# Denominators and shift rows turned by small DMAs, queries ahead of their step's scores, FFN weights converted by ScalarE, value biases in four quarters

**Profile.** The page is one execution under the profiler, slowest core; times in us unless marked ns, Lnnn a source line. Parts: engine busy times, 40 slices in busy tenths (PEclk is TensorE's granted clock), DMA queues, the critical chain, the costliest instruction groups (busy, mean ns, idle before and its releaser), DMA issues.

```text
span 113.4 us, 2407 instructions; the slowest of 8 cores (112.8 to 113.4 us)
## 1 busy us (share of the span) xinstructions
PE 103.7 (91%) x915; PEld 76.0 (67%) x915; DVE 68.1 (60%) x159; ACT 56.3 (50%) x86; POOL 74.0 (65%) x87
## 2 busy tenths in 40 slices
PE   6959999999979999999999999999999899996930
PEld 2414556859965887687788768778886787762920
DVE  5104698569299669578867956885682020865442
ACT  3245493750771486278148627814842864921400
POOL 2217459459999589949958994995899699202020
PEclk9999999999999999999999999999999999999999
DMA  2899500100000000000000000000000000000001
GB/s 62 167 333 301 205 0 6 30 0 0 0 0 6 0 0 6 3 0 0 9 3 0 0 0 0 6 0 0 0 6 0 0 0 6 0 0 0 0 3 46
DMA packets 1951, 3.39 MB, mean 30 GB/s; under 512 B 241, under 2 KB 979, under 8 KB 1940
## 3 DMA queue, kind: packets, MB, share of 16 engines
q1 hardware_dynamic: 1752, 2.94, 8.7%
q10 hardware_dynamic: 188, 0.30, 1.0%
HBM read 2.88 MB, written 0.13 MB: 27 GB/s over the span
## 4 chain that ended last, share of the span: by engine, by line
PE 76%; issue 8%; DVE 7%; DMA 5%; POOLq 1%; POOL 1%; ACT 0%; SPq 0%; DVEq 0%
PE mscore L694 15%; PE score L727 14%; PE ctx_ps L736 13%; PE score L728 12%; DMA xT_sb<-in_xT 5%; DVE mx_part L451 4%; PE misc L783 3%; PE score L634 3%; PE ctx_ps L743 3%; PE misc L788 2%; PE ctx_ps L668 2%; PE ctx_ps L656 2%; PE misc L641 2%; DVE wffn L554 1%; PE score L648 1%
## 5 line engine op out<-in xcount | busy, mean ns | idle before, releaser
L451 DVE TENSOR_REDUCE mx_part<-mscore 128x1 f32<-128x512 f32 x64 | 41.2, 686 | 18.1 <-PE mscore L694 17.8
L323 POOL TENSOR_TENSOR p_half<-p_f 128x512 f32<-128x512 f32 x30 | 38.4, 1279 | 9.1 <-ACT p_f L422 9.0
L422 ACT ACTIVATE p_f<-score 128x1024 f32<-128x1024 f32 x32 | 32.3, 1025 | 11.1 <-PE score L728 10.9
L727 PE MATMUL score<-q_hl,k_hi 128*128 128x256 f32 x128 | 33.5, 294 | 0.4 <-ACT q_hm L397 0.4
L728 PE MATMUL score<-q_hm,k_lo 65*128 65x256 f32 x128 | 32.2, 284 | 0.0
L727 PEld LDWEIGHTS score<-q_hl,k_hi 128*128 128x128 f32 x128 | 24.3, 190 | 3.4 <-ACT q_hm L397 2.2
L694 PE MATMUL mscore<-k_hi,q_hh 128*128 128x512 f32 x64 | 24.4, 438 | 1.3 <-DVE mx_part L451 0.7
L728 PEld LDWEIGHTS score<-q_hm,k_lo 65*128 65x128 f32 x128 | 24.4, 191 | 0.7
L332 POOL TENSOR_TENSOR p_fold<-p_half 128x256 f32<-128x256 f32 x30 | 22.4, 747 | 2.4
L694 PEld LDWEIGHTS mscore<-k_hi,q_hh 128*128 128x128 f32 x64 | 11.0, 189 | 8.9 <-issue 8.0
L736 PE MATMUL ctx_ps<-p_f,vals 128*32 128x256 f32 x256 | 15.5, 382 | 0.0
(11 more groups left out here) (118 smaller groups left out, 111.6 us busy)
## 6 DMA issues: line engine op xcount, KB each, us to landing
xT_sb<-in_xT SPq DMA_DIRECT2D x4, 256.0 KB, 6.1
vw_sb<-in_vw SPq DMA_DIRECT2D x1, 708.0 KB, 8.3
wint<-in_ffw SPq DMA_DIRECT2D x1, 576.0 KB, 9.8
qw_sb<-in_qw ACTq DMA_DIRECT2D x1, 264.0 KB, 3.4
resid<-in_x SPq DMA_DIRECT2D x1, 128.0 KB, 8.9
out<-resid SPq DMA_DIRECT2D x2, 64.0 KB, 1.6
wq_parts<-wq_lo SPq DMA_DIRECT2D x1, 82.5 KB
latw_sb<-in_latw SPq DMA_DIRECT2D x1, 81.5 KB, 3.0
```

The lines of the kernel that those rows point to most:

```text
L323: nc.gpsimd.tensor_tensor(p_half[g % 4][:, :], p_f[g % NP][:, 0:2 * T], p_f[g % NP][:, 2 * T:4 * T], ALU.add).then_inc(half_ok, 1)
L422: nc.scalar.activation(p_f[g % NP][:, :], score[g % 2][:, :], ACT.Exp, scale=SCALE).then_inc(pf_ok, 1)
L451: nc.vector.reduce_max(mx_part[:, hd * TT + t, c:c + 1], bank(4 + n % 2), AX.X).then_inc(piece_max, 1)
L727: nc.tensor.matmul(o, k_hi2[:, kt], q_hl[:, head_cols(hd)], start=True, stop=False)
```

**Starting point.**

| what | value |
|---|---|
| median of 3 runs (lowest, highest) | 115.19 us (114.85, 115.19) |
| profiled execution | 115.21 us; span of its slowest core 113.4 us |
| granted TensorE clock of the eight cores | 0.988 to 1.0 |
| busy: PE, DVE, ACT, POOL | 91%, 60%, 50%, 65% |
| chain that ended last: PE, issue, DVE, DMA | 76%, 8%, 7%, 5% |
| GpSimd per step: halving L323, folding L332 | 1279 ns, 747 ns |
| ScalarE idle before its 7 context copies (L402) | 19.8 us in all |
| output DMA, 64 KB, from issue to landing | 1.6 us |

**Reference program.**

```python
# D_MODEL, N_HEADS, D_K, D_C, D_HR = 128, 8, 128, 32, 32; 2048 tokens
c_q, c_kv = h_t @ W_DQ + b_DQ, h_t @ W_DKV + b_DKV
q = concat(c_q @ W_UQ + b_UQ, c_q @ W_QR + b_QR)        # per head, 160 wide
k = concat(c_kv @ W_UK + b_UK, h_t @ W_KR + b_KR)       # the last 32 shared by the heads
v = c_kv @ W_UV + b_UV
attn = softmax(q @ k.T / sqrt(160))
x = layernorm(h_t + concat_heads(attn @ v) @ W_O + b_O)
h = silu(x @ (w_gate / 127).T) * (x @ (w_up / 127).T)
out = layernorm(x + h @ (w_down / 127).T)
```

**Change tried.** Denominators: the sums over the keys now accumulate in the last 32 partitions of `ctx_ps`, one round of the contraction beside three value tiles; two small DMAs per head turn one partition of the copied sums into columns of `den` (heads 0 to 6; head 7 keeps matmuls, on one partition). Shift rows of heads 1 to 7 are written by two small DMAs per head in place of `rows` and its copy. The queries of head + 3 move from behind the next step's scores to ahead of them. The conversion of the FFN weights and of their high parts moves from VectorE to ScalarE, at later steps. The bias row is summed by eight matmuls in four quarters and spread by one, and the residual takes it on VectorE in place of GpSimd.

```diff
 def sums_ps(hd):
-    return bank(5)[:, 0:T] if hd == HEADS - 1 else ctx_ps[:, T:2 * T]
+    return (bank(5)[:, 0:T] if hd == HEADS - 1 else ctx_ps[:, T:2 * T])[SUM:P, :]    # SUM = P - R
 # sync engine
+    def shift_row(hd):
+        sp.wait_ge(shift_ok, (hd + 1) * TT)
+        for t in range(TT):
+            n = hd * TT + t
+            sp.dma_start(q_hm[FEAT:FEAT + 1, n * P:(n + 1) * P].bitcast(F32),
+                         shift[:, n:n + 1].bitcast(F32)).then_inc(row_dma[hd % 2], 16)
+    def sums(hd):
+        sp.wait_ge(ctx_ok, hd + 1)
+        for t in range(TT):
+            n = hd * TT + t
+            sp.dma_start(den[:, n:n + 1], ctx_sb[SUM:SUM + 1, hd, T + t * P:T + (t + 1) * P]).then_inc(den_in[hd % 2], 16)
+    shift_row(1)
+    for hd in range(1, HEADS):
+        if hd + 1 < HEADS:
+            shift_row(hd + 1)
+        sums(hd - 1)
 # ScalarE, after the exponential of step g
+    if g == WFFN_AT:                      # STEPS + 1; before: QUERY_STEP, on VectorE
+        act.wait_ge(in_ffn, 16)
+        nc.scalar.mul(wffn[:, :], wint[:, :], WSCALE).then_inc(wffn_ok, 1)
+    if g == WHI_AT:                       # 2 * STEPS + 1; before: 2 * STEPS + ROW_STEP, on VectorE
+        act.wait_ge(wffn_ok, 1)
+        nc.scalar.copy(wffn_hi[:, :], wffn[:, 0:2 * H]).then_inc(wffn_hi_ok, 1)
-    if s == ROW_STEP and hd + 1 < HEADS:
-        shift_row(hd + 1)
 # VectorE
-    nc.vector.reciprocal(rden[:, head_tiles(hd)], misc[:, :].rearrange("p (t c) -> p t c", t=TT)[:, :, D]).then_inc(den_ok, 2)
+    dve.wait_ge(den_in[hd % 2], (hd // 2 + 1) * TT * 16)
+    nc.vector.reciprocal(rden[:, head_tiles(hd)], den[:, head_tiles(hd)]).then_inc(den_ok, 2)
 # TensorE
+    def output_bias():
+        for n in range(HEADS):
+            q = slice((n % VG) * R, (n % VG + 1) * R)
+            last = nc.tensor.matmul(bias_out[q, :], bv_sb[:, n:n + 1].to_broadcast([P, R]), wo_sb[:, n, :],
+                                    start=(n < VG), stop=(n >= VG), skip_group_check=True)
+        last.then_inc(bias_ps, 1)
+    def spread_bias():
+        pe.wait_ge(bias_ok, 1)
+        nc.tensor.matmul(bias_out, per_row[:, :].to_broadcast([P, P]), bias_sb[:, :], start=True, stop=True).then_inc(bias_ps, 1)
 def scores(g):
-    pe.wait_ge(row_in, hd + 1)
+    if hd: pe.wait_ge(row_dma[hd % 2], (hd + 1) // 2 * TT * 16)
+    else: pe.wait_ge(row_in, 1)
 def contract(hd):
-    for s in range(STEPS):
-        for a in range(A):
-            last = keys_times_values(hd * STEPS + s, a)
-    last.then_inc(pv_ok, 1)
-    pe.wait_ge(fold_ok, (hd + 1) * STEPS)
-    for s in range(STEPS):
-        last = sum_of(hd * STEPS + s)
+    pe.wait_ge(fold_ok, hd * STEPS + 2)
+    for r in range(ROUNDS):               # 5
+        for q in range(VG - 1):
+            last = keys_times_values(hd, r * (VG - 1) + q)
+        if r == 0:
+            last = keys_times_values(hd, KT - 1)
+        if r == ROUNDS - 1:
+            last.then_inc(pv_ok, 1)
+        if r:
+            if r > 2:
+                pe.wait_ge(fold_ok, hd * STEPS + r)
+            last = sum_of(hd * STEPS + r - 1)
 def project_context(hd):
-    for t in range(TT):
-        nc.tensor.matmul(outp(hd, t)[:, D:OC], ctx_sb[:, hd, T + t * P:T + (t + 1) * P], per_row[:, :], ...)
+        for t in range(TT):               # head 7 only
+            nc.tensor.matmul(outp(hd, t)[:, D:OC], ctx_sb[SUM:SUM + 1, hd, T + t * P:T + (t + 1) * P], ones[SUM:SUM + 1, 0:1], ...)
 # TensorE's loop over the steps g
-    if s == ROW_STEP and hd + 1 < HEADS:
-        ...
-        rows(hd + 1)
+    if queries_in(g) is not None:
+        ...
+        queries(queries_in(g))
     if g == 1:
-        output_bias(range(5))
+        output_bias()
     ...
     if g and g + 1 < NG:
         scores(g + 1)
-    if queries_in(g) is not None:
-        pe.wait_ge(row_in, hd + 2)
-        ...
-        queries(queries_in(g))
-    if g == 2:
-        output_bias(range(5, HEADS + 1))
+    if g == 3:
+        spread_bias()
```

More of the change, by code:

```diff
@@ L46, in attention_ffn @@
     VG = P // R
+    ROUNDS = 5
+    SUM = P - R
     OC = D + 1
@@ L67, in attention_ffn @@
     PROJECT_STEP, SHIFT_STEP, ROW_STEP, QUERY_STEP = 0, 1, 2, 3
-    WFFN_AT, WHI_AT, WLO_AT = QUERY_STEP, 2 * STEPS + ROW_STEP, 3 * STEPS + ROW_STEP
+    WFFN_AT, WHI_AT, WLO_AT = STEPS + 1, 2 * STEPS + 1, 3 * STEPS + ROW_STEP
     def queries_in(g):
@@ L146, in attention_ffn @@
         ctx_sb = sb("ctx_sb", [P, HEADS, 2 * T])
+        den = sb("den", [P, TILES])
         rden = sb("rden", [P, TILES])
@@ L187, in attention_ffn @@
         bias_ps, bias_ok, bias_sum = sem("bias_ps"), sem("bias_ok"), sem("bias_sum")
+        den_in = [sem(f"den_in{n}") for n in range(2)]
+        row_dma = [sem(f"row_dma{n}") for n in range(2)]
         ctx_ok, outp_ok, den_ok, added = sem("ctx_ok"), sem("outp_ok"), sem("den_ok"), sem("added")
@@ L274, in keys_lo @@
                                         ALU.subtract).then_inc(klo_ok, 1)
[L276 to L281, removed]
             def queries_hi(hd):
@@ L337, in _ @@
                 fold(g)
-                if g == STEPS:
-                    biased_rows()
             for n in range(2):
@@ L368, in _ @@
             act.wait_ge(const, CONST_ALL)
-            nc.scalar.mul(ident_r[:, :], ident[:, :], 0.5).then_inc(ident_ok, 1)
+            nc.scalar.copy(ident_r[:, :], ident[:, :]).then_inc(ident_ok, 1)
             act.wait_ge(wq_ps, 1)
@@ L408, in last_context @@
                 act.wait_ge(ones_ok, HEADS)
-                nc.scalar.copy(ctx_sb[:, HEADS - 1, T:2 * T], sums_ps(HEADS - 1)).then_inc(sum_out, 1)
+                nc.scalar.copy(ctx_sb[SUM:P, HEADS - 1, T:2 * T], sums_ps(HEADS - 1)).then_inc(sum_out, 1)
             shift_row(0)
@@ L477, in denominators @@
             def denominators(hd):
-                dve.wait_ge(outp_ok, (hd + 1) * TT)
                 if hd == HEADS - 1:
+                    dve.wait_ge(outp_ok, (hd + 1) * TT)
                     for t in range(TT):
@@ L483, in denominators @@
                 else:
-                    nc.vector.reciprocal(rden[:, head_tiles(hd)],
-                                         misc[:, :].rearrange("p (t c) -> p t c", t=TT)[:, :, D]).then_inc(den_ok, 2)
+                    dve.wait_ge(den_in[hd % 2], (hd // 2 + 1) * TT * 16)
+                    nc.vector.reciprocal(rden[:, head_tiles(hd)], den[:, head_tiles(hd)]).then_inc(den_ok, 2)
             def add_context(hd):
@@ L520, in _ @@
             nc.vector.memset(per_row[:, :], 1.0 / R).then_inc(filled, 1)
-            nc.vector.memset(k_lo1[FEAT:FEAT + 1, :].bitcast(F32), -1.0).then_inc(filled, 1)
+            nc.vector.memset(k_lo1[FEAT:FEAT + 1, :].bitcast(F32), -0.5).then_inc(filled, 1)
             queries_lo(0)
@@ L542, in _ @@
                     queries_lo(2)
+                if g == 2:
+                    dve.wait_ge(bias_ps, 1)
+                    nc.vector.tensor_tensor(bias_sb[:, :], bias_out, bo_sb, ALU.add).then_inc(bias_ok, 1)
                 if g == STEPS:
[L545 to L548, removed]
+                    dve.wait_ge(bias_ps, 2)
+                    dve.wait_ge(in_res, 16)
+                    nc.vector.tensor_tensor(resid[:, :, :], bias_out.unsqueeze(1).to_broadcast([P, TT, D]), resid[:, :, :],
+                                            ALU.add).then_inc(resid_ok, 1)
+                if queries_in(g) is not None:
+                    queries_lo(queries_in(g))
                 if s == ROW_STEP and hd and hd + Q_EARLY - 1 < HEADS:
                     queries_hi(hd + Q_EARLY - 1)
[L551 to L558, removed]
                 if g == WLO_AT:
@@ L659, in output_weights @@
                     last.then_inc(wvo_ps, 1)
[L661 to L671, removed]
+            def output_bias():
[6 more added lines that the diff above has]
+                pe.wait_ge(bias_ok, 1)
+                nc.tensor.matmul(bias_out, per_row[:, :].to_broadcast([P, P]), bias_sb[:, :],
+                                 start=True, stop=True).then_inc(bias_ps, 1)
             def query_biases():
@@ L708, in scores @@
                 if s == 0:
-                    pe.wait_ge(row_in, hd + 1)
+                    if hd:
+                        pe.wait_ge(row_dma[hd % 2], (hd + 1) // 2 * TT * 16)
+                    else:
+                        pe.wait_ge(row_in, 1)
                     if hd < Q_EARLY:
@@ L729, in scores, with keys_times_values @@
                 last.then_inc(score_ok, 1)
[L731 to L737, removed]
+            def keys_times_values(hd, kt):
+                q = VG - 1 if kt == KT - 1 else kt % (VG - 1)
+                g, a = hd * STEPS + kt // A, kt % A
+                return nc.tensor.matmul(ctx_ps[q * R:(q + 1) * R, 0:T], vals[:, kt, :], p_f[g % NP][:, a * T:(a + 1) * T],
+                                        start=(kt < VG - 1 or kt == KT - 1), stop=(kt >= KT - VG), skip_group_check=True)
             def sum_of(g):
                 s = STEP[g][1]
```

(60 more changed lines are left out.)

**Effect.** New time over old: 0.956, so faster.

| what | before | after |
|---|---|---|
| median of 4 runs (lowest, highest) | 115.12 us (114.85, 115.19) | 110.02 us (109.90, 110.14) |
| profiled execution; span of its slowest core | 115.21; 113.4 us | 110.10; 108.3 us |
| busy: PE, DVE, ACT, POOL | 91%, 60%, 50%, 65% | 92%, 62%, 51%, 68% |

The ratio is 0.956 (0.954 to 0.958): 5.1 us less, in the page's span as well. These lines of the page of after are its span, the engine line of TensorE, the shares of the chain, and the DMA issues of the two new transfers (KB each, us from issue to landing).

A forecast was written before the change was run, and what follows sets the result against it. TensorE was taken to set the pace through the attention stage. Gains of 6.9 us less about 1 us at head 1 and 0.5 us late gave net 5.4 us: 109.8 us, range 107.6 to 112.4.

The forecast's parts named there:

- Denominators, 2.4 us: TensorE's path per head: removing the denominator matmuls saves 0.34 us a head, 2.4 us for seven heads.
- Row matmuls and the wait for the row's copy, 0.8 and 1.3 us: TensorE: two row matmuls gone, 0.8 us over seven heads; scores no longer waiting for ScalarE's row copy, 1.3 us.
- Bias 1.6 us and conversion 0.8 us: Chain: bias matmuls fall from 1.38 + 0.89 to about 0.7 us; VectorE's 1.51 us weight conversion hides on ScalarE, saving 0.8.
- Given back at head 1, about 1 us: Head 1's scores, otherwise starting near 28.4 us, come before a small DMA lands: about 1 us lost.
- Given back late, about 0.5 us: Late in the run TensorE meets GpSimd's folds: about 0.5 us lost.
- The way to the other side that the forecast named: Transfers of 128 four-byte words take 4 us or more; seven heads' scores wait 1 us and more: 117 us; slower: 0.09.

**Why the prediction was right, and which of its terms were off.**

The forecast was 109.8 us (107.6 to 112.4), the measured time 110.02. The main cause: matmuls that stood in TensorE's fixed order between the scores and contractions of each head were replaced by small DMAs, which only the first scores of heads 1 and 7 wait for. A head lasted 9.91 us and lasts 9.28: 0.63 us less, against 0.62 summed in the forecast, four heads in a row.

By stretches the forecast's terms give 1.68 us up to the first contraction, 2.48 over the next four heads, 1.78 over three more, and a loss of 0.5 at the end. The traces show 1.64, 2.53, 1.74 and a loss of 0.80. The middle, which is most of the gain, came out as sized. In the first stretch two errors of about half a microsecond cancelled, which is luck. The end cost more than forecast, and for another reason.

- **Denominators, 2.4 us: the cause confirmed, the size about right.** The forecast took 0.34 us of TensorE for each of seven heads. With two such matmuls a head added back ahead of the projection, and their results read by nobody, the kernel took 112.88 us, 2.8 us more. Of this 0.10 us a head, 0.7 in all, is the projection matmuls running slower behind them, while the kernel before had the projection ahead; some 2.1 us belong to the matmuls themselves, known to about 0.35. So it was TensorE's time, not a wait of VectorE, that the change saved. The seventh share (head 6's) was not saved, as the end shows below, which leaves 2.0 us for six.
- **Row matmuls and the wait for the row's copy, 0.8 and 1.3 us: about right.** With rows made by matmul and ScalarE copy again, and the queries behind the scores, the kernel took 111.66 us, 1.5 us more net of the transfer's cost at head 1; its head lasts 9.58 us, 0.30 more, and 0.12 (rows), 0.05 and 0.16 (first scores) can be read from its chain. That the queries went ahead of the scores gave nothing: with them alone put back the kernel took 110.01 us. One part was missed: at head 7 the 0.36 us of waiting for the copy were counted as gained whole, but 0.25 us of waiting for the transfer took their place.
- **Bias 1.6 us and conversion 0.8 us: mis-sized together.** The forecast added the two up. The kernel with rows by matmul, which has the short bias and the conversion on ScalarE, reaches its first contraction 1.85 us sooner than the kernel before (8.51 against 10.36 us after the start of the output weights' copy). That is what the two gave, not 2.4 us. Of the bias, TensorE's own time fell from 2.27 to 0.86 us (0.64 for the quarters, 0.22 for the spreading, where the forecast had 0.7), but the pieces behind it wait for VectorE's maxima, so that only 0.17 us of the first 0.74 reach the next scores. With the bias alone put back the kernel took 110.52 us, 0.4 more, and with the conversion alone 110.36, 0.5 more. Each is partly hidden behind the wait for the row's transfer: their first contractions come 9.24 and 9.18 us after that copy's start, 0.73 and 0.67 later than with rows by matmul, but only 0.52 and 0.46 later than in the changed kernel (8.72). How the 1.85 us divide is not shown.
- **Given back at head 1, about 1 us: half of it.** The shifts are ready at 27.1 us, the first of the two transfers holds the queue for 0.53 us, the second lands 2.08 us after its issue, and the scores start at 29.81 us instead of some 0.5 us sooner: against the rows by matmul the first contraction comes 0.21 us later although 0.28 us of row matmul and copy wait is gone. The forecast had the scores ready near 28.4 us and the row about 1 us later; the row came some 0.4 us later than that, but the scores would have been some 0.9 us later than 28.4. With this smaller cost and the smaller gain above, the first contraction came 1.64 us sooner.
- **Given back late, about 0.5 us: 0.8 us, and in another place.** The forecast had TensorE meet GpSimd's folds. No TensorE instruction waits for one; the loss stands behind the start of the last contraction. From there to the end of its sums it was 2.38 us before (97.54 to 99.92) and is 3.05 (91.64 to 94.69). Behind that, the last denominator matmuls take 0.55 us instead of 0.39.

The last point in lines of the traces: VectorE's halving and folding of the last two steps and GpSimd's last fold, in the timelines, first of the kernel before, then of after.

```profile
96.89 0.83 DVE L585 TENSOR_TENSOR p_half<-p_f 128x512 f32<-128x512 f32 x1 [3.63 <-ACT p_f L422]
97.76 0.43 DVE L592 TENSOR_TENSOR p_fold<-p_half 128x256 f32<-128x256 f32 x1
98.10 0.69 DVE L585 TENSOR_TENSOR p_half<-p_f 128x512 f32<-128x512 f32 x1
98.82 0.42 DVE L592 TENSOR_TENSOR p_fold<-p_half 128x256 f32<-128x256 f32 x1
...
96.45 0.73 POOL L332 TENSOR_TENSOR p_fold<-p_half 128x256 f32<-128x256 f32 x1
```

```profile
91.33 0.76 DVE L607 TENSOR_TENSOR p_half<-p_f 128x512 f32<-128x512 f32 x1 [3.85 <-ACT p_f L439]
92.12 0.84 DVE L614 TENSOR_TENSOR p_fold<-p_half 128x256 f32<-128x256 f32 x1
92.88 0.68 DVE L607 TENSOR_TENSOR p_half<-p_f 128x512 f32<-128x512 f32 x1
93.60 0.42 DVE L614 TENSOR_TENSOR p_fold<-p_half 128x256 f32<-128x256 f32 x1
...
91.62 1.06 POOL L351 TENSOR_TENSOR p_fold<-p_half 128x256 f32<-128x256 f32 x1
```

The last exponential ends 1.07 us after the last scores in both kernels (97.82 and 92.26), and the last sum needs VectorE's last fold behind it. Before, the fold was ready 1.42 us after that exponential (99.24), after, 1.76 us (94.02): GpSimd's last fold now falls among VectorE's and both take longer (0.84 instead of 0.43, 1.06 instead of 0.73). So the 0.67 us are two parts of 0.34. First, head 6's denominator matmuls came just ahead of the last contraction: without them it starts 0.34 us earlier (0.45 us after the last scores instead of 0.79), but the exponential and the folds do not, so removing them moved only the wait. Second, the fold comes 0.34 us later. From the end of that fold to the end of the sums it is the same, 0.68 us before and 0.67 after, although all sums now go through one quarter of the array and the last two follow each other (0.77 us for them), where four sums in four quarters took 0.52. These last sums in the chain, of before and of after:

```profile
99.41 0.52 PE mscore L743 x8
...
93.93 0.77 PE mscore L772 x4
```

So the shared quarter costs nothing that can be seen here. (The last contraction has its own order, which the diff does not show: two of its sums now run among the products and two behind them.) No run put this end alone back; the division was read from the traces. In the run with rows by matmul, which keeps the new end, it is 0.68 us from the last fold (95.31) to the end of the sums (95.99) as well; with the denominator matmuls added back it is 0.87 (96.32 to 97.19), as the contraction starts later there.

The way to the other side that the forecast named, transfers of 4 us or more, did not occur: they land in 1.9 to 2.6 us (medians 2.1 for the rows, 2.0 for the denominators), and a pair of rows is there some 2.7 us after its shifts, ahead of the scores at heads 2 to 6.

**What to carry to other kernels.**

Where one engine's order is the chain, a group of small instructions on it costs its whole time in every round, unless the chain leaves that engine there. A transfer of 512 bytes that landed in about 2 us, and a pair of them in 2.7, cost nothing here where the next use was some 3.6 us away (shifts at 53.7 us, scores at 57.3) and cost a wait where it was nearer, at the first and the last round; read that distance for each. Terms of a sum that lie in the same stretch are not added without asking which wait ends last there: bias and conversion together gave 1.85 us of the 2.4 counted. What is removed just ahead of the end gains only if the end hangs on the same engine.

**What the runs showed of the hardware.**

VectorE and GpSimd held each other up where both worked on SBUF operands: beside the pairs above, the weight conversion took 1.59 us before (31.65 to 33.24), while GpSimd was still at a halving, and 0.97 us in the run that put it back on VectorE, where GpSimd's halving, started after it, took 1.79 us instead of 1.28. The Trainium skill, page "SBUF — State Buffer", section "Who interferes with whom", says that the two share a pair of ports, for an instruction of VectorE with two inputs in SBUF or in a two-port mode, and that the order of issue, not the shape of the instruction, decides which of them blocks. The traces agree in the order: in each pair the one that started later grew, by 0.08 to 0.62 us. Each grew by less than the two overlapped, the conversion of the kernel before by 0.62 us of 0.98.

A transfer of 128 single words took the queue that issues it 0.47 to 0.59 us for the rows and 0.47 to 0.77 us for the denominators, and two in a row were issued one after the other (27.11 and 27.69 us at head 1); the forecast had counted the landing time alone. Twenty matmuls of 32 columns took the same 2.3 us whether the four sums came behind the sixteen products in four quarters of the array (1.86 + 0.43) or one sum beside each three products (51.98 to 54.28).
